# Edge tiles packed back to back, with a shared unit visited once for each of its two tiles

**Profiler page.** How to read it: one execution, slowest core, us unless ns; L and a number is a source line. 1 busy time by engine, 2 the same in 40 slices (tenths; PEclk the granted TensorE clock), 3 DMA queues, 4 the chain that set the end, 5 groups by cost and what they waited for, 6 DMA issues and landing times. The chain is left out here.

```text
span 7655.6 us, 117666 instructions
## 1 busy us (share of the span) xinstructions
PE 4684.6 (61%) x18699; PEld 3151.9 (41%) x18700; DVE 4150.2 (54%) x15842; ACT 958.2 (13%) x2748; POOL 5137.0 (67%) x5178
## 2 busy tenths in 40 slices
PE   0133333333333777777777777766888888888871
PEld 0011121121122454555454555434556566656551
DVE  7755555555553566666666666643433344434433
ACT  0000000000000122222222222210111111111110
POOL 0277777777775777677776776727777777777750
PEclk9999999999998788888888888878998999989995
DMA  1000000000002223233322322344444444444454
GB/s 49 5 9 10 9 9 9 9 9 9 9 9 74 54 60 59 54 59 58 58 58 57 57 56 57 56 63 107 111 109 110 109 109 109 109 109 109 109 81 137
DMA packets 365816, 467.84 MB, mean 61 GB/s; under 512 B 183582, under 2 KB 263844, under 8 KB 364968
## 3 DMA queue, kind: packets, MB, share of 16 engines
q0 software_dynamic: 193536, 300.01, 20.4%
q1 hardware_dynamic: 118444, 113.19, 4.9%
q10 hardware_dynamic: 53628, 52.77, 2.1%
HBM read 411.08 MB, written 54.51 MB: 61 GB/s over the span
## 5 line engine op out<-in xcount | busy, mean ns | idle before, releaser
L636 POOL DMA_INDIRECT ring<-tab,idx x3584 | 3616.8, 1009 | 1327.2 <-issue 1018.5
L469 POOL DMA_INDIRECT sorted<-rec,slot_at x1568 | 1501.8, 958 | 849.7 <-issue 537.8
L1110 PE MATMUL agg_ps<-msg,onehot 128*128 x3568 | 1198.7, 488 | 607.6 <-DVE msg L898 572.2
L1404 DVE TENSOR_SCALAR onehot<-niota,nrow,weight 128x128 f32<-128x128 f32 x1784 | 624.9, 367 | 1356.2 <-PE agg_ps L1515 1243.3
L1515 PE MATMUL agg_ps<-ring,onehot 128*128 x3568 | 1004.1, 432 | 442.8 <-SPq L1381 416.4
L1110 PEld LDWEIGHTS agg_ps<-msg,onehot 128*128 128x128 f32 x3568 | 779.3, 235 | 832.2 <-issue 711.8
L1515 PEld LDWEIGHTS agg_ps<-ring,onehot 128*128 128x128 f32 x3568 | 733.3, 213 | 700.8 <-issue 592.1
L572 PE MATMUL counts_ps<-onehot,not_before 128*128 128x101 bf16 x1568 | 386.9, 267 | 558.4 <-DVE slot_f L499 558.4
L484 DVE TENSOR_SCALAR onehot<-iota_f,rows 128x101 bf16<-128x101 f32 x1568 | 402.0, 282 | 468.0 <-PE counts_ps L572 371.4
L873 DVE TENSOR_TENSOR onehot<-niota,nrow 128x256 f32<-128x256 f32 x892 | 380.7, 427 | 448.9 <-PE agg_ps L1110 201.4
L898 DVE TENSOR_TENSOR msg<-ring,msg x446 | 547.0, 1226 | 119.3 <-ACT msg L1213 49.4
(11 more groups left out here) (262 smaller groups left out, 4937.2 us busy)
## 6 DMA issues: line engine op xcount, KB each, us to landing
chunk_rows<-chunk_row_numbers SPq DMA_DIRECT2D x113, 512.0 KB
ring<-tab,idx POOLq DMA_INDIRECT x3584
sorted<-rec,slot_at POOLq DMA_INDIRECT x1568, 2.1
xb<-in_x ACTq DMA_DIRECT2D x25, 512.0 KB
tab<-rows ACTq DMA_DIRECT2D x25, 512.0 KB, 3.0
base<-x ACTq DMA_DIRECT2D x25, 512.0 KB, 3.3
base<-base SPq DMA_DIRECT2D x25, 512.0 KB, 4.2
out_rows<-base ACTq DMA_DIRECT2D x25, 512.0 KB, 3.0
```

What stands on the lines that cost most here:

```text
L469: nc.gpsimd.indirect_dma_start(core.sorted, bass.IndirectOffsetOnAxis(ap=slot_at[:, s:s + 1], axis=0), rec[:, s, :], None).then_inc(scatte ...
L636: core.nc.gpsimd.indirect_dma_start(ring[:, slot, 0:width], None, table, bass.IndirectOffsetOnAxis(ap=idx[:, slot:slot + 1], axis=0))\
L1110: nc.tensor.matmul(out, onehot[:, c, :], msg[:, bass.ds(q % 2, 1), c, :].rearrange("p a m -> p (a m)"), start=place == "first" and c == 0, ...
L1404: dve.tensor_scalar(onehot[:, c, :], core.niota[:, :], core.nrow[:, bass.ds(q * CHUNKS + c, 1)], weight[:, bass.ds(q * CHUNKS + c, 1)], AL ...
```

**Old kernel.**

| | us |
|---|---|
| median of three runs | 7639.88 (7638.08 to 7649.28) |
| profiled execution, its own time | 7657.3 |
| its span | 7655.6 |
| granted TensorE clock, mean of the span | 0.899 |
| GpSimd busy | 5137.0 (67%) |
| TensorE busy | 4684.6 (61%) |
| VectorE busy | 4150.2 (54%) |

**Computes.**

```python
# layer 0: attention over the edges of each source node, 4 heads of 64
e_ob = sigmoid(s_src[src] + s_dst[dst] + att_b);  ev = exp(e_ob - max)
attn = ev / segment_sum(ev, src)[src]
heads = [segment_sum(attn[:, l:l+1] * h_em[dst], src) for l in range(4)]   # then x + heads, x + experts(layernorm)
# layer 1: weighted mean over the edges, then a linear layer, then an FFN on the better half of the nodes
agg = segment_sum(edge_weight[:, None] * x[dst], src);  degree = segment_sum(edge_weight, src)
x = x + relu(agg / degree @ W.T + b);  x = x + routed_ffn(layernorm(x))
```

**Patch.** A tile's edges are no longer rounded up to whole units. Each tile has max(2048, its edges) places, and tiles follow one another without a gap, so a unit can hold the end of one tile and the start of the next. Such a unit is gathered once and visited twice, as the `last` visit of one tile and the `first` of the next; the number of visits is the unit's number plus the tile's. A place holds the row modulo 256, so that the one-hot of a tile (rows 0 to 127 or 128 to 255 by the tile's parity) is zero at the other tile's edges. In layer 0 a unit's scores and messages are still made once, those of a shared unit with two one-hots; in layer 1 VectorE, not TensorE, reports a ring place as free, one visit after its last use.

```diff
-MIN_UNITS = 4
-MAX_UNITS = E // UNIT + 1 + MIN_UNITS * (T - 1)
+MIN_SLOTS = 2048
+MAX_SLOTS = E + MIN_SLOTS * (T - 1)
...
-            ch.link(dve.tensor_scalar(e.src, e.src, P - 1, None, ALU.bitwise_and))
+            ch.link(dve.tensor_scalar(e.src, e.src, 2 * P - 1, None, ALU.bitwise_and))
...
-            ch.link(dve.tensor_scalar(nunits_i[:, :], nunits_i[:, :], 9, None, ALU.logical_shift_right))
-            ch.link(dve.tensor_scalar(nunits[:, :], nunits_i[:, :], float(MIN_UNITS), None, ALU.max))
+            ch.link(dve.tensor_scalar(nslots[:, :], totals_ps[:, 0:T + 1], float(MIN_SLOTS), None, ALU.max))
+            ch.link(dve.tensor_tensor_scan(core.base_f[:, 1:T + 1], nslots[:, 0:T], zeros[:, 0:T], 0.0, ALU.add, ALU.add))
...
 def over_slices(...):
-            unit(lo, t, i, "first")
+            visit(lo, t, i, "first")
...
-            with eng.Fori(lo + 1, late) as u:
-                unit(u, t, i, "inner")
+            with eng.Fori(lo + 1, early) as u:
+                visit(u, t, i, "inner")
...
-            unit(late, t, i, "late")
-            unit(late + 1, t, i, "last")
+            visit(early, t, i, "early")
+            visit(early + 1, t, i, "late")
             if not first:
                 slices[SLICES * i + 2](s - 1)
+            visit(early + 2, t, i, "last")
...
 # layer 0, VectorE
-            def unit(q, t, i, place):
-                onehots(q, 0)
...
-                scores(q + 1)
-                onehots(q, 1)
-                turned(q + 3)
+            def visit(q, t, i, place):
+                v = q + t
+                if place in ("first", "inner"):
+                    turned(q + 2, i % 2)
+                elif place == "early":
+                    turned(q + 2, i % 2, both=True)
+                elif place == "late":
+                    turned(q + 2, (i + 1) % 2)
+                onehots(q, v, i % 2, 0)
+                if place != "first":
+                    messages(q, v)
+                    scores(q + 1)
+                if CH > 2:
+                    onehots(q, v, i % 2, 1)
...
 # layer 0, TensorE
-                score(q + 2, t + 1 if place in ("late", "last") else t)
+                if place != "last":
+                    score(q + 2, *{"first": (t,), "inner": (t,), "early": (t, t + 1), "late": (t + 1,)}[place])
...
 # layer 1, VectorE (TensorE walks the same visits)
-                for c in range(CHUNKS):
-                    dve.wait_ge(agg_done, CHUNKS * q + (c + 1 - CHUNKS) + FAR)
+                v = q + t
+                for c in range(CH):
+                    dve.wait_ge(agg_done, CH * v + (c + 1 - CH) + FAR)
...
+                    if c % 2 and place != "first":
+                        dve.sem_inc(freed, 2)
...
 # layer 1, GpSimd
-            gather_rounds(core, pool, 1, idx_ready, agg_done, lambda u, c: CHUNKS * u + (c + 2 - CHUNKS * RING1 + FAR), gathered, core.tab1, D, idx, ring)
+            gather_rounds(core, pool, 1, idx_ready, freed, lambda u, c: CH * u + (c + 2), gathered, core.tab1, D, idx, ring)
```

More of the change, by code:

```diff
@@ L35 @@
 PAD_SRC = NP
-MIN_UNITS = 4
-CHUNKS = 4
-UNIT = CHUNKS * P
-MAX_UNITS = E // UNIT + 1 + MIN_UNITS * (T - 1)
+MIN_SLOTS = 2048
+CHUNKS = (4, 4)
+RINGS = (8, 4)
+MAX_SLOTS = E + MIN_SLOTS * (T - 1)
+MAX_UNITS = tuple(MAX_SLOTS // (c * P) + 1 for c in CHUNKS)
 LOOK = 4
-RING0, RING1 = 8, 4
 ROWS_AT_ONCE = 4
-MAX_ROUNDS0, MAX_ROUNDS1 = (MAX_UNITS + RING0) // RING0, (MAX_UNITS + RING1) // RING1
-CS = -(-(CHUNKS * (MAX_UNITS + LOOK + 2 * RING0) + -(-(EJ * P - E) // P)) // P) * P
+MAX_ROUNDS = tuple((units + ring + 1) // ring for units, ring in zip(MAX_UNITS, RINGS))
+CS = -(-max(CHUNKS[0] * RINGS[0] * (MAX_ROUNDS[0] + 1), MAX_SLOTS // P + LOOK * CHUNKS[0] + -(-(EJ * P - E) // P) + 2) // P) * P
 REC = 3
@@ L255, in _ @@
             nc.gpsimd.iota(nindex_i[:, :], [[1, 1]], base=0, channel_multiplier=-1).then_inc(consts_ready, 1)
-            for t in (core.ident_f, core.ident_b, w.spread):
+            for t in (core.ident_f, w.spread):
                 nc.gpsimd.memset(t[:], 0.0).then_inc(masks, 1)
@@ L259, in _ @@
                 nc.gpsimd.memset(t[:], 1.0).then_inc(masks, 1)
-            pool.wait_ge(masks, 6)
-            for t in (core.ident_f, core.ident_b):
+            pool.wait_ge(masks, 5)
+            for t in (core.ident_f,):
                 nc.gpsimd.affine_select(out=t[:, :], in_=t[:, :], compare_op=ALU.not_equal, fill=1.0, base=0,
@@ L285, in _ @@
             ch.step(dve.tensor_copy(core.iota_f[:, :], iota_i[:, :]))
-            ch.step(dve.tensor_scalar(core.niota[:, :], iota_i[:, :], -1.0, None, ALU.mult))
-            ch.step(dve.tensor_copy(core.nindex[:, :], nindex_i[:, :]))
+            for odd in range(2):
+                ch.step(dve.tensor_scalar(core.niota[:, odd, :], iota_i[:, :], -1.0, float(-P * odd), ALU.mult, ALU.add))
+                ch.step(dve.tensor_scalar(core.nindex[:, odd:odd + 1], nindex_i[:, :], float(-P * odd), None, ALU.add))
             ch.step(dve.memset(zeros[:, :], 0.0))
@@ L314, in _ @@
[L314 to L322, removed]
@@ L324, in _ @@
-            ch.link(dve.tensor_scalar(core.base_f[:, T:T + 1], core.base_f[:, T:T + 1], float(LOOK * UNIT), None, ALU.add))
+            ch.link(dve.tensor_scalar(nslots[:, :], totals_ps[:, 0:T + 1], float(MIN_SLOTS), None, ALU.max))
+            ch.step(dve.memset(core.base_f[:, 0:1], 0.0))
+            ch.link(dve.tensor_tensor_scan(core.base_f[:, 1:T + 1], nslots[:, 0:T], zeros[:, 0:T], 0.0, ALU.add, ALU.add))
+            ch.link(dve.tensor_copy(start_i[:, :], core.base_f[:, :]))
+            for layer in range(2):
+                unit_bits = (CHUNKS[layer] * P).bit_length() - 1
+                ring_bits = RINGS[layer].bit_length() - 1
+                ch.link(dve.tensor_scalar(first_i[:, :], start_i[:, :], unit_bits, None, ALU.logical_shift_right))
+                ch.step(dve.tensor_copy(core.cuts[:, layer, :, 0], first_i[:, :]))
+                ch.step(dve.tensor_scalar(core.cuts[:, layer, 0:T, 1], first_i[:, 1:T + 1], -2.0, None, ALU.add))
+                ch.link(dve.tensor_scalar(count_i[:, :], first_i[:, T:T + 1], float(RINGS[layer] + 1 - layer), None, ALU.add))
+                ch.link(dve.tensor_scalar(core.rounds_i[:, layer:layer + 1], count_i[:, :], ring_bits, None, ALU.logical_shift_right))
@@ L623, in gather_rounds @@
 def gather_rounds(core, pool, layer, idx_ready, used, used_count, gathered, table, width, idx, ring):
-    deep = (RING0, RING1)[layer]
-    rounds = pool.snap(pool.value_load(core.rounds_i[0:1, layer:layer + 1], min_val=1, max_val=(MAX_ROUNDS0, MAX_ROUNDS1)[layer]))
+    deep, chunks = RINGS[layer], CHUNKS[layer]
+    rounds = pool.snap(pool.value_load(core.rounds_i[0:1, layer:layer + 1], min_val=1, max_val=MAX_ROUNDS[layer]))
     with pool.Fori(0, rounds) as r:
@@ L630, in gather_rounds @@
                 pool.wait_ge(idx_ready[k // (deep // 2)], r * 16 + 16)
-            for c in range(CHUNKS):
+            for c in range(chunks):
                 if c % 2 == 0:
@@ L634, in gather_rounds @@
                     pool.sem_inc(core.rounds, 1)
-                slot = CHUNKS * k + c
+                slot = chunks * k + c
                 core.nc.gpsimd.indirect_dma_start(ring[:, slot, 0:width], None, table,
@@ L641, in load_indices @@
 def load_indices(core, sp, layer, idx, idx_ready, r, half):
[L643 to L646, removed]
+    slots = CHUNKS[layer] * RINGS[layer]
+    n = slots // 2
+    sp.dma_start(idx[:, half * n:(half + 1) * n].bitcast(I32), core.dsts[:, bass.ds(r * slots + half * n, n)]).then_inc(idx_ready[half], 16)
 def indices_done(core, sp, idx_ready, rounds):
@@ L652, in indices_done, with tile_cuts, last_unit @@
         sp.sem_inc(core.rounds, 1)
[L655 to L663, removed]
+def tile_cuts(core, eng, layer, t):
+    _, (lo, early) = core.nc.values_load_multi_w_load_instructions(
+        core.cuts[0:1, layer, bass.ds(t, 1), 0:2].rearrange("p a c -> p (a c)"), engines=(eng.engine,), min_val=0,
+        max_val=MAX_UNITS[layer])
+    return eng.snap(lo), eng.snap(early)
+def last_unit(core, eng, layer):
+    return eng.snap(eng.value_load(core.cuts[0:1, layer, T, 0:1], min_val=0, max_val=MAX_UNITS[layer]))
 def idle(*_):
@@ L670, with over_slices @@
 SLICES = 3
-def over_slices(core, eng, unit, tile_end, slices, last_slices):
+def over_slices(core, eng, layer, visit, tile_end, slices, last_slices):
     def supertile(s, first):
@@ L680, in supertile @@
             t = s * QUAD + i
-            lo, late = tile_cuts(core, eng, t)
-            unit(lo, t, i, "first")
+            lo, early = tile_cuts(core, eng, layer, t)
+            visit(lo, t, i, "first")
             if not (first and i == 0):
@@ L699, in over_slices @@
         supertile(s, False)
-    tile_end(T - 1, QUAD - 1, ST - 1, last_unit(core, eng))
+    tile_end(T - 1, QUAD - 1, ST - 1, last_unit(core, eng, layer))
     for piece in slices:
@@ L768, in layer0 @@
         core.rounds = sem("rounds")
```

(132 more changed lines are left out.)

95 lines of the change are left out of this document (49 added, 46 removed).

**After the run.** Faster: a run takes 4.4% less time than it did.

| | before | after |
|---|---|---|
| median, us | 7644.58 (four runs) | 7309.48 (7297.16 to 7333.27, four runs) |
| ratio, with its 95% interval | | 0.9563 (0.9535 to 0.9592) |
| profiled execution, span, us | 7655.6 | 7295.4 |
| granted TensorE clock, mean | 0.899 | 0.934 |
| layer 0, first to last aggregation matmul, us | 2616.5 | 2477.9 |

The medians differ by 335 us, the two profiled executions by 360: differences of some 20 us in one stage are not to be read closely. All ratios are of runs in the faster of two states that the chip shows; one run of eight of the old kernel with more passes fell in the other (8669 us, granted clock 0.554) and is left out. Of the 360, layer 0 gave 139, layer 1 gave 214; the rest of the program gave 8.

What follows compares the result with a forecast made beforehand. Layer 1 was taken as bound by GpSimd's gathers, layer 0 as paced by VectorE and TensorE together. 7640 - 140 (layer 1) + 10 (layer 0), and some 5 us less in sorting, gave 7505 us, range 7395 to 7620 us.

Steps and rivals of the forecast that it cites:

- 140 us gained in layer 1: Layer 1: net gain counted out of 227 us less gathering, after more matmuls and ring places held longer.
- 10 us lost in layer 0: Layer 0: plus 10 us, the waits for landed rows set against the exposed aggregation matmuls.
- 404 units and 503 visits: Both layers: about 404 units, 44 fewer, and about 503 visits where there were 446, 57 more passes on TensorE.
- the price of a pass: Layer 1, TensorE: each of 57 more aggregation passes costs 2.25 us, 128 us in all.
- must pay for both 227 us less gathering and 128 us more matmuls: Layer 1: TensorE's 409 us wait for gathered rows covers both, leaving about 54 us of slack.
- a ring whose places are held longer: Layer 1: with a ring of four units, places held longer, some of the 227 us gain goes back.
- is no longer bound by the gathers alone: Layer 0: VectorE waits only 38 us for landed rows, while GpSimd waits 165 us for messages.
- VectorE and TensorE set the pace together: Layer 0: these two engines, not the gathers alone, were taken to bound the layer.
- about even: Layer 0, VectorE: 42 messages dropped against one-hots made for 57 more visits.
- part of 153 us for TensorE's passes: Layer 0: 57 more passes at 2.7 us, 153 us, going in part under TensorE's 572 us of waits for messages.
- 38 us of waits for landed rows: Layer 0: VectorE's landing waits, set against the exposed matmuls to leave plus 10 us.
- the plus sign before the passes: Layer 0: TensorE's 57 more passes, at 2.7 us each, were to lengthen the layer by their exposed part of 153 us.

**Why the prediction was wrong.**

The prediction said 7505 us: 140 us gained in layer 1, 10 us lost in layer 0, 5 us gained in sorting. The change took the kernel from 7645 to 7309 us; in the profiles layer 1 gained 214 us and layer 0 gained 139. The main cause is the gathers that fell away in layer 1: with 224 of its gathers left out of the old kernel, and nothing else changed in that layer, it became 289 us shorter, 1.29 us a gather, and with 204 put back into the new kernel it became 258 us longer. The 176 that the change removes come to 227 us by that price, and 214 were seen.

**The counts held.** 404 units and 503 visits were forecast; the trace has 404 messages and 503 passes (the aggregation of a visit's four chunks). Only the gathers of layer 0 fell by 160 where 176 were forecast.

**Layer 1, the step that failed: the price of a pass.** The prediction saw rightly that this layer goes at the pace of GpSimd's gathers. It then said that TensorE's wait for gathered rows "must pay for both 227 us less gathering and 128 us more matmuls", 57 passes at the mean of 2.25 us, and that some of the gain goes back through a ring whose places are held longer. Fifty more passes in the old kernel lengthened this layer by 1 us, and with VectorE's one-hots for them too it was 4 us shorter, within scatter. They cost next to nothing even where much of the wait was already used: in the old kernel with 224 gathers fewer, the passes took back 7 of 289 us. The mean of 2.25 us was itself the price of a TensorE that often waits. An aggregation matmul takes 377 ns at least and 792 ns at most; with 224 gathers fewer the granted clock of the layer rose from 0.91 to 0.96, and all its matmuls, the same in number, took 104 us less. So the new kernel's TensorE is busy for 1843 us in this layer, the old one's for 1845, with 57 passes more. Of the 227 us some 13 went back, not 87. GpSimd's wait for a free place, now reported by VectorE, is 44 us, where it was 80; that report was not tried alone.

**Layer 0: right on the gathers, wrong on TensorE.** The prediction read from the waits that layer 0 "is no longer bound by the gathers alone", and that held: 168 gathers fewer alone gave 33 us there, and 156 put back into the new kernel cost 25. It then held that "VectorE and TensorE set the pace together", set "42 messages" against the one-hots of "57 more visits" as "about even", and added part of 153 us for TensorE's passes: by its sum some 48 us, as 10 remained after 38 us of waits for landed rows. Measured apart, on the old kernel:

| part | measured in layer 0 | scaled to the change |
|---|---|---|
| 50 messages with their logits left out | -90 us | 42: -76 us |
| 168 gathers left out as well | -53 us more | 160: -51 us |
| 50 more visits, TensorE's passes | -43 us | 57: -49 us |
| 50 more visits, VectorE's comparisons | +46 us | 57: +52 us |
| sum | | -124 us, of -139 seen |

The failed step here is the plus sign before the passes: each was to cost part of 2.7 us, and 50 of them made the layer 43 us shorter (30 us by the medians of the kernel). Messages against one-hots were near even in VectorE's time, 70 us less and 75 more, but not in the layer, where 76 us were gained and 52 lost. The cost of a whole visit, TensorE's and VectorE's part together, was 3 us for 50, within the scatter.

The table is an estimate, and its sum is no proof. The gathers' row depends on where it is measured: the 53 us come from an execution 31 us faster than the median of its runs, and 25 us for 156 gathers put back into the new kernel would make the row -26 and the sum -99. So 15 to 40 us of layer 0 stay unexplained. VectorE's longest wait for a store of table rows, 0.5 to 16.8 us in these runs, moves each of these times by itself. The new order around a shared unit was not tried alone; in the new kernel it shows as 152 us in which the scores wait for the turned one-hot.

**Why passes shortened layer 0.** In the old kernel TensorE waited 572 us for messages there, at a granted clock of 0.83. Two aggregations of one unit each, from the timeline of the old kernel (start, length, group, and the wait before):

```profile
3614.33 3.61 PE L1110 MATMUL agg_ps<-msg,onehot 128*128 x8 [4.28 <-DVE msg L898]
...
3618.45 2.16 PE L1110 MATMUL agg_ps<-msg,onehot 128*128 x8 [0.41 <-DVE msg L898]
```

After a wait of 4.28 us eight matmuls take 3.61 us, and the next eight, after a wait of 0.41 us, take 2.16 us. The granted clock is 0.50 from 3614.6 to 3618.0 us and 1.00 from there to 3624.8: the two levels, 1.2 and 2.4 GHz. The 50 added passes stand in such places, each matmul right ahead of its twin in the first unit of a tile: the median of the added ones is 641 ns, against 383 for all others. With them the clock rose to 0.87, and all other matmuls took 176 us less in sum, against 186 us for the passes themselves. The Trainium skill, "TensorE: Matmul & The Clock Gate", Part 1, has it so: "the default state is throttled, and activity releases the throttle". The trace agrees, with 0.83 and 0.87. That the clock is what made the layer shorter was not isolated. VectorE's waits for stores of table rows fell in the same run from 39 to 29 us, which may be part of the 43 us.

**What to carry to other kernels.**

Price added work on a waiting engine by a run, not by its mean: the mean of TensorE here held the slow clock, and added work gave some of that back. Even the 2.16 us that a pass took near the fast level were not paid. Where engines wait for each other, equal busy time is not an equal price: in layer 0, 74 us less of VectorE (with 50 messages left out, and ScalarE's part of them) gave 90 us, and 58 us more (one-hots of 50 more visits) cost 46. And divide the program into stages before a gather is priced: leaving one out was worth 1.29 us in one layer and 0.2 to 0.3 in the other.

**What the runs showed of the hardware.**

More matmuls made a stage shorter: 50 redundant passes, 186 us of TensorE time, took layer 0 from 2617 to 2574 us, at a granted clock of 0.87 for 0.83, and the kernel to 0.9955 (0.9938 to 0.9972) of its time.

A gather of 128 rows holds GpSimd for the same median time at two lengths of rows, 272 bytes in layer 0 and 1024 in layer 1. The two answers on the kernel before, one for each layer (min/median/max ns):

```profile
L636 POOL DMA_INDIRECT ring<-tab,idx x1785: 938/944/1966, 2429.3 to 5005.9; - x199
```

```profile
L636 POOL DMA_INDIRECT ring<-tab,idx x1785: 940/946/2020, 5138.2 to 7419.0; - x199
```

The means differ, and the other way from the bytes: 1055 ns in layer 0 and 964 in layer 1. So at these lengths a gather costs GpSimd by its number and not by its bytes. The Trainium skill, "DMA: Bandwidth & Descriptors", section on SWDGE, HWDGE and iDMA, says that descriptors of such a DMA are computed by a program on a GpSimd core; medians of 944 and 946 ns at row sizes almost four times apart fit that.
